# Two-layer macaron network on eight cores: scatters of token numbers moved, first expert's weights in eight pieces, the mixer's tail reordered

### Which function is being tuned?

```python
x = x + 0.5 * L0_ffn(layernorm(x))    # 8 experts, the best 2 weighted
x = x + L0_attn(layernorm(x))
x = x + 0.5 * L0_ffn(layernorm(x))
x = x + 0.5 * L1_ffn(layernorm(x))    # routed stage, first time
x = x + L1_attn(layernorm(x))         # mixer
x = x + 0.5 * L1_ffn(layernorm(x))    # routed stage, second time

# L1_attn
h = x @ in_w.T + in_b
h = silu(depthwise_conv(h, width=4))
xp = h @ xp_w.T + xp_b
a = exp(-exp(xp[..., :16])); b = silu(xp[..., 16:]) * sum(h, -1)
state = state * a_t + b_t             # scan over the tokens
out = ys @ out_w.T + out_b            # 16 -> 1024

# L1_ffn
light_out = ffn(x, w1_light, w2_light)          # 1024 -> 512 -> 1024
sel_idx = top_k(coor_descent_route(x), 1024)    # 1024 of the 2048 tokens
routed_out = ffn(x[sel_idx], w1_heavy, w2_heavy)  # 1024 -> 4096 -> 1024
out = light_out + zeros.at[sel_idx].set(routed_out)
```

### What was edited?

Token numbers: the sixteen scatters leave the loop over the first-layer blocks. Eight are issued ahead of block 4, once the chosen rows are back in SBUF (`f_sel`), eight behind block 31. The first expert's weights (2 MB, for b = 1) are loaded in eight pieces behind the second-layer blocks 8 to 15, where they were one load ahead of block 4. In the mixer the transposes of back tiles 0 to 3 come ahead of a convolution and their copies ahead of a silu. Tiles 4 to 15 use the banks 6 and 7 in turn, tiles 4 to 7 are copied by VectorE ahead of the scan, and from tile 8 on the transposes follow one output matmul later. The list of semaphore names, reordered too, is left out.

```diff
@@ -598,9 +598,12 @@
     return GS, GT, BE, W
 
 
-def moe_first_weights(g, m, ev, k):
-
-    ev.inc(g.dma_start(out=moe_views(m)[3][2], in_=m.H["L0_ffn_We"][0]), "moe_w2", (k, 0), 16)
+def moe_first_weights(g, m, ev, k, chunks=range(IC)):
+
+    first, last = chunks[0], chunks[-1]
+    part = slice(first, last + 1)
+    ev.inc(g.dma_start(out=moe_views(m)[3][2][:, part, :], in_=m.H["L0_ffn_We"][0][:, part, :]), "moe_w2",
+           (k, 0) if last == IC - 1 else (k, "chunk", last), 16)
 
 
 def moe_pool(g, m, ev, k):
@@ -1369,22 +1372,21 @@
         ev.inc(g.indirect_dma_start(
             m.gsel_h[:, :], bass.IndirectOffsetOnAxis(ap=m.SLOTI[:, t:t + 1], axis=0), m.LNX[:, t, :], None,
             bounds_check=m.last_sel, oob_is_err=False), "f_scat", (k, t), 16)
+    if k[1] == 1:
+        g.wait_ge(*ev.at("f_sel", (k, 3)))
+        scatter_numbers(g, m, ev, k, range(8))
     for hc in range(4, 32):
         g.wait_ge(*ev.at("f_m1", (k, hc - 4)))
         ev.inc(g.dma_start(out=W1[:, hc % 4, :, :], in_=m.w1pk_h[hc].rearrange("p (ic f) -> p ic f", ic=IC)),
                f"wslot_a{hc % 4}", (k, hc), 16)
-        if k[1] == 1 and hc < 4 + NT:
-            t = hc - 4
-            ev.inc(g.indirect_dma_start(
-                m.idsel_h[:, :], bass.IndirectOffsetOnAxis(ap=m.SLOTI[:, t:t + 1], axis=0), m.IDS[:, t:t + 1], None,
-                bounds_check=m.last_sel, oob_is_err=False), "f_ids", (k, t), 16)
-    if k == (0, 1):
-        g.wait_ge(*ev.at("f_m1", (k, 31)))
-        moe_first_weights(g, m, ev, (1, 0))
+    if k[1] == 1:
+        scatter_numbers(g, m, ev, k, range(8, NT))
     for j in range(4, 32):
         g.wait_ge(*(ev.at("f_m2", (k, j - 4)) if j != 19 else ev.at("f_ob", (k, 0, 7))))
         ev.inc(g.dma_start(out=W2[:, j % 4, :, :], in_=m.w2hp_h[j].rearrange("p (j f) -> p j f", j=2)),
                f"wslot_b{j % 4}", (k, j), 16)
+        if k == (0, 1) and 8 <= j < 16:
+            moe_first_weights(g, m, ev, (1, 0), range(j - 8, j - 7))
         if k[1] == 1 and j >= 24:
             last_scatter(g, m, ev, k, 0, j - 24)
         if k[1] == 0 and j >= 20:
@@ -1404,6 +1406,14 @@
     g.wait_ge(*ev.at("f_yst", (k, 15)))
     for t in range(NT):
         gather_back(g, m, ev, k, 1, t)
+
+
+def scatter_numbers(g, m, ev, k, tiles):
+
+    for t in tiles:
+        ev.inc(g.indirect_dma_start(
+            m.idsel_h[:, :], bass.IndirectOffsetOnAxis(ap=m.SLOTI[:, t:t + 1], axis=0), m.IDS[:, t:t + 1], None,
+            bounds_check=m.last_sel, oob_is_err=False), "f_ids", (k, t), 16)
 
 
 def gather_back(g, m, ev, k, half, t):
@@ -1820,6 +1830,15 @@
 BACK = [range(0, 4), range(4, 8), range(8, 10), range(10, 12), range(12, 14), range(14, 16)]
 
 
+def back_bank(t):
+
+    return 7 if t < 4 else 6 + t % 2
+
+
+def back_evac_key(t):
+    return "ln_ev1" if 4 <= t < 8 else "ln_ev0"
+
+
 def front_evac_key(t):
     return "ln_ev0" if t in EARLY_ACT else "ln_ev1"
 
@@ -1899,9 +1918,11 @@
                "m_om", (b, t, half))
 
     def back_turn(t):
-        if t > 0:
+        if 0 < t < 4:
             t_.wait_ge(*ev.at("ln_ev0", (back, t - 1)))
-        ln_group_turn_pe(t_, m, ev, back, t, 7)
+        elif t >= 6:
+            t_.wait_ge(*ev.at(back_evac_key(t - 2), (back, t - 2)))
+        ln_group_turn_pe(t_, m, ev, back, t, back_bank(t))
 
     for t in range(8):
         front_turn(t)
@@ -1923,12 +1944,12 @@
             project(0)
         if q in TILE_AT:
             early_tile(TILE_AT[q], 0)
+        if q >= 28:
+            back_turn(q - 28)
         if q >= 1:
             convolve(q - 1)
         if q in TILE_AT:
             early_tile(TILE_AT[q], 1)
-        if q >= 28:
-            back_turn(q - 28)
     convolve(31)
     t_.wait_ge(*ev.at("m_oacc", (b, 7, 1)))
     t_.wait_ge(*ev.at("ln_ev0", (back, 3)))
@@ -1944,9 +1965,9 @@
             mm = t_.matmul(m.pair[t % 3][:, ts(half, 512)], a.YSB[0:17, ts(t)], m.OWTP[:, ts(half, 512)],
                            start=True, stop=True)
         ev.inc(mm, "m_om", (b, t))
-        if t >= 12:
-            back_turn(t - 4)
-    for t in range(12, NT):
+        if t >= 13:
+            back_turn(t - 5)
+    for t in range(11, NT):
         back_turn(t)
 
 
@@ -1995,33 +2016,30 @@
         raw(q)
         if q == 0:
             front_rows(FRONT[3])
+        if q >= 28:
+            ln_group_evac(s_, m, ev, back, q - 28, 7, True)
         if q >= 1:
             silu(q - 1)
         if q == 18:
             gates(0)
         if q == 26:
             ln_group_std_act(s_, m, ev, back, BACK[0], True)
-        if q >= 29:
-            ln_group_evac(s_, m, ev, back, q - 29, 7, True)
         if 27 <= q < 31:
             ln_group_row_act(s_, m, ev, back, BACK[0], q - 27)
-    ln_group_evac(s_, m, ev, back, 3, 7, True)
     silu(31)
-    gates(1)
     ln_group_std_act(s_, m, ev, back, BACK[1], True)
     for t in BACK[1]:
         ln_group_row_act(s_, m, ev, back, BACK[1], t)
-    for t in BACK[1]:
-        ln_group_evac(s_, m, ev, back, t, 7, True)
+    gates(1)
     for group in BACK[2:]:
         ln_group_std_act(s_, m, ev, back, group, True)
         for t in group:
             ln_group_row_act(s_, m, ev, back, group, t)
-        if 10 <= group[0] < 14:
-            for t in group:
-                ln_group_evac(s_, m, ev, back, t - 2, 7, True)
+        if group[0] >= 12:
+            for t in range(group[0] - 4, group[0] - 2):
+                ln_group_evac(s_, m, ev, back, t, back_bank(t), True)
     for t in range(12, NT):
-        ln_group_evac(s_, m, ev, back, t, 7, True)
+        ln_group_evac(s_, m, ev, back, t, back_bank(t), True)
 
 
 def ssm_dve(v, m, ev, b):
@@ -2118,10 +2136,12 @@
             token_product(t)
             if t == 4:
                 ln_group_scale_dve(v, m, ev, back, BACK[0], True)
+    ln_group_scale_dve(v, m, ev, back, BACK[1], True)
     v.wait_ge(*ev.at("m_xm", (b, 1)))
     ev.inc(v.tensor_copy(out=a.XPS, in_=m.pair[3][0:80, :]), "m_xp", (b, 1))
+    for t in BACK[1]:
+        ln_group_evac(v, m, ev, back, t, back_bank(t), False)
     scan(1)
-    ln_group_scale_dve(v, m, ev, back, BACK[1], True)
     for i, group in enumerate(BACK[2:]):
         for t in group:
             v.wait_ge(*ev.at("m_om", (b, t)))
```

More of the change, by code:

```diff
@@ L57 @@
     "wslot_a0", "wslot_a1", "wslot_a2", "wslot_a3", "wslot_b0", "wslot_b1", "wslot_b2", "wslot_b3", "f_slot",
[L58 to L61, removed]
+    "f_scat", "f_sel", "f_m1", "f_m2", "f_ob", "f_yst", "f_acc", "f_back0", "f_back2", "f_back3", "f_ids", "f_back4",
+    "f_back5", "f_back6", "f_back7", "f_idx", "f_yev_a", "f_yev_v", "f_idl", "f_put", "f_bc", "f_m2l", "f_h1",
+    "f_m1l", "f_selt_a", "f_selt_v", "f_selm", "f_hh", "f_u", "f_e", "f_ln", "m_ow", "m_hm", "m_xm", "m_raw", "m_dg",
+    "m_sil", "m_cm", "m_oacc", "m_ys", "m_om", "m_owt", "m_owc", "m_xp", "m_keep", "m_ea", "m_ab",
 ]
```

### Where does the old version spend its time?

How to read it: one execution, slowest core, us unless ns; L and a number is a source line. 1 busy time by engine, 2 the same in 40 slices (tenths; PEclk the granted TensorE clock), 3 DMA queues, 4 the chain that set the end, 5 groups by cost and what they waited for, 6 DMA issues and landing times.

```text
span 6151.6 us, 71728 instructions; the slowest of 8 cores (6099.3 to 6151.6 us)
## 1 busy us (share of the span) xinstructions
PE 5301.8 (86%) x25093; PEld 2258.8 (37%) x25569; DVE 2565.0 (42%) x5088; ACT 1980.0 (32%) x2147; POOL 645.8 (10%) x879
## 2 busy tenths in 40 slices
PE   3999899888999797957899989998889998978678
PEld 2444322333444243422344433223244443433233
DVE  4435355556445602342124353555564364033600
ACT  2002277776001222441110024777740032134220
POOL 1100011000001114012120000110000011231122
PEclk9999899999999798977999989999999998989699
DMA  6841266201311124216441113650121111342073
GB/s 115 110 72 35 35 103 102 38 9 42 57 34 26 42 63 102 45 28 127 99 91 28 38 42 57 103 96 16 21 57 35 34 32 47 89 73 43 27 118 76
DMA packets 133049, 370.14 MB, mean 60 GB/s; under 512 B 40326, under 2 KB 46790, under 8 KB 124256
## 3 DMA queue, kind: packets, MB, share of 16 engines
q0 software_dynamic: 96320, 297.04, 26.9%
q1 hardware_dynamic: 36384, 68.48, 4.4%
HBM read 525.02 MB, written 75.71 MB: 98 GB/s over the span
## 4 chain that ended last, share of the span: by engine, by line
PE 69%; DVE 12%; issue 8%; ACT 5%; DMA 3%; SPq 1%; DVEq 0%; POOLq 0%; POOL 0%; another core or an unknown queue 0%; ACTq 0%
PE ps L648 26%; PE ps L1596 7%; PE ps L1582 6%; PE ps L1859 4%; PE ps L817 3%; PE ps L981 3%; DMA WBIGH<-w1pk_scr 2%; PE ps L995 2%; PE ps L996 2%; PE ps L1870 2%; ACT SCR L1034 2%; PE ps L835 2%; PE ps L890 2%; PE ps L1531 1%; PE ps L847 1%
## 5 line engine op out<-in xcount | busy, mean ns | idle before, releaser
L648 PE MATMUL ps<-SCRB,LNXT 128*128 128x512 bf16 x5008 | 1117.5, 379 | 5.9
L722 DVE SCALAR_TENSOR_TENSOR X<-ps,G,X 128x1024 f32<-128x1024 f32 x512 | 657.0, 1284 | 909.0 <-PE ps L648 905.9
L648 PEld LDWEIGHTS ps<-SCRB,LNXT 128*128 128x128 bf16 x5120 | 498.4, 98 | 592.4
L648 PE MATMUL ps<-LNXP,LNXT 128*128 128x512 bf16 x3008 | 669.0, 382 | 4.5 <-issue 1.3
L1034 ACT ACTIVATE SCR<-ps,NEGM 128x1024 bf16<-128x1024 f32 x512 | 544.2, 1112 | 203.2 <-PE ps L982 202.5
L1582 PE MATMUL ps<-LNXP,WBIGH 128*128 128x512 bf16 x2004 | 461.5, 390 | 74.9 <-DMA WBIGH<-w1pk_scr 65.9
L648 PEld LDWEIGHTS ps<-LNXP,LNXT 128*128 128x128 bf16 x3072 | 302.4, 99 | 368.1 <-issue 11.4
L1034 ACT ACTIVATE X<-ps,NEGM 128x1024 bf16<-128x1024 f32 x256 | 285.4, 1115 | 131.8 <-PE ps L982 131.3
L1582 PEld LDWEIGHTS ps<-LNXP,WBIGH 128*128 128x128 bf16 x2048 | 203.1, 100 | 332.1 <-issue 106.9
L817 PE MATMUL ps<-LNXT,POOLC 128*128 128x512 bf16 x958 | 273.1, 403 | 36.6 <-DVE MX L1057 26.0
L1034 ACT ACTIVATE INFLTM<-ps,NEGM 128x1024 bf16<-128x1024 f32 x256 | 284.3, 1110 | 0.0
(11 more groups left out here) (420 smaller groups left out, 7145.8 us busy)
## 6 DMA issues: line engine op xcount, KB each, us to landing
WBIGH<-L_attn_Wt POOLq DMA_DIRECT2D x128, 512.0 KB, 5.3
SCRB<-L_ffn_We POOLq DMA_DIRECT2D x20, 2048.0 KB, 15.5
WBIGH<-w1pk_scr POOLq DMA_DIRECT2D x128, 256.0 KB, 3.0
INFL<-w2hp_scr POOLq DMA_DIRECT2D x128, 256.0 KB, 3.0
LNXP<-L_ffn_We POOLq DMA_DIRECT2D x12, 2048.0 KB, 13.8
X<-L_attn_x SPq DMA_DIRECT2D x8, 2048.0 KB, 55.3
WBIGH<-L_attn_in_w POOLq DMA_DIRECT2D x64, 256.0 KB, 3.6
out<-X SPq DMA_DIRECT2D x8, 2048.0 KB, 33.0
```

The costliest lines, as they stand in the source:

```text
L648: mm = t_.matmul(pair[:, ts(half, 512)], m.LNXT[:, ic, ts(t)], W[(e + 2) % 3][:, ic, ts(half, 512)], start=(ic == 0), stop=(ic == IC - 1))
L722: ev.inc(v.scalar_tensor_tensor(out=x, in0=pair, scalar=m.G05[:, t, e:e + 1], in1=x, op0=ALU.mult, op1=ALU.add), "moe_acc", (k, i))
```

### How long did it take before?

| what | value |
|---|---|
| time, median of 3 runs (lowest, highest) | 6489.0 us (6350.48, 6554.86) |
| the profiled execution's own time, its span | 6153.21 us, 6151.6 us |
| spans of the 8 cores | 6099.3 to 6151.6 us |
| mean granted TensorE clock of the cores | 0.934 to 0.939 |
| busy: TensorE, VectorE, ScalarE, GpSimd | 86%, 42%, 32%, 10% of the span |
| chain that ended last: PE, DVE, issue, ACT, DMA | 69%, 12%, 8%, 5%, 3% |
| loads of first-layer blocks (L1362 and L1374), median to landing | 3.0 us |
| loads of X, stores of X, 2 MB each, median to landing | 55.3 us, 33.0 us |

### What happened to the run time?

Change in run time: -1.6%.

| | before | after |
|---|---|---|
| ratio of the times, 95% interval | | 0.9844, 0.9829 to 0.9859 |
| median of 10 runs (lowest, highest) | 6458.4 us (6167.0, 6697.0) | 6075.5 us (6065.1, 6577.4) |
| the profiled execution's own time | 6153.2 us | 6070.4 us |
| spans of the 8 cores | 6099.3 to 6151.6 us | 6053.4 to 6068.7 us |
| mean of the 8 spans | 6132.4 us | 6060.3 us |

The medians can't be compared: seven of the ten runs of before, and two of after, had the cores of a die at a lower clock, and the ratio leaves such runs out. It is 1.56%, or 96 us of the 6167 us that the other runs of before start from.

What follows compares the result with a forecast made beforehand. The prediction took TensorE to bound the kernel, waiting at three places of each half. It summed 50 us from the scatters and 36 us from the mixer to 86 us of 6489: 6403 us, range 6260 to 6480.

Steps and rivals of the forecast that it cites:

- That the first layer waits for weights, and that the scatters are why: Heavy FFN, second routed stage: first-layer matmuls lose 88 us to late weight blocks and lower clock; moving scatters gains 50.
- the mixer's term: Mixer: output matmuls, earlier transposes and two banks gain 18 us, twice, 36 us in all.
- I take its small packets to wait their turn behind the large ones: Weight queue, second routed stage: the scatter of 128 four-byte numbers between weight blocks waits behind the residual's large packets.
- That the eight early scatters may still hold block 4 back: First layer, second routed stage: scatters ahead of block 4 may delay it, one reason for counting 50 of 88 us.
- The first expert's weights in pieces I count at zero: First expert's weights, loaded in pieces: gain of zero, since no row shows them ending a wait.
- Output matmuls ahead of the transposes: Mixer's tail: output matmuls no longer stand behind four transposes, for which VectorE waited 12.72 us; 10 us gained.
- transposes ahead of a convolution: Mixer: transposes moved ahead of the convolution no longer wait 2.15 us, three times; 6 us gained.
- two banks: Mixer's last transposes: two banks in turn take some of their 1.37 us waits; 2 us gained.

### Why was the prediction right in its sum and wrong in its mechanism?

The forecast was 86 us of 6489 us, 1.3%. The kernel became 1.56% faster (ratio 0.9844, 0.9829 to 0.9859), which on the forecast's scale is 6388 us. **The main cause has two parts. The mixer is 47 us shorter in the mean of the cores, and shorter on each of them. And the scatters of four-byte rows no longer stand between the first layer's weight blocks: its matmuls fell from 155.8 to 128.6 us for the first sequence and from 133.2 to 127.1 us for the second, in the mean of the cores; less what the transposes ahead of them grew by, that is 26 us in the mean and 40 us on core 2, the slowest before.**

- **That the first layer waits for weights, and that the scatters are why: right.** The forecast read 88 us of waits and low clock on the core of the profile and counted 50 as gained. With the scatters alone moved the first layer took 130.6 and 130.8 us in the mean of the cores, nearly what it took with the whole change. What the mixer's 47 us leave of 96 us is 49 us. This agreement is partly of the metric, and partly luck: the mean of the cores gained 26 us there, core 2 gained 40 us, and the mixer's term, 11 us too small, made up for it. Core 0 waited only 25.3 us for weights before and waits 25.0 us after: it gained nothing there, and its transposes grew by 15 us.
- **The step that failed: "I take its small packets to wait their turn behind the large ones".** The reason given was the residual's traffic beside the scatters. With that traffic held back until the first layer was over and the scatters left in place, the first layer of the first sequence still took 130 to 139 us on every core, against 110.7 us undisturbed. With the traffic there and all scatters behind the last block, it took 110.8 to 115.2 us. With the scatters left between the blocks, but each row 64 bytes wide and not 4, it took 110.7 to 111.3 us, and the whole kernel 6078 us without any of the change. So the four-byte writes are what blocks the transfers, and the large packets are their victims. The DMA records of the traces say so. The scatters' own packets took some 10 to 20 ns in the mean before. The 4096-byte packets of the weight blocks took about 380 and 610 ns before (core 2, first and second sequence), 714 and 655 ns with the residual held back, and 207 and 221 ns with wide rows. Half of them took 159 ns in every case; the mean is raised by the 8 to 16% that took over 1 us, of which there was none with wide rows. The Trainium skill, "DMA: Bandwidth & Descriptors", section "Specifications", says that transfers below 512 bytes are done as a read, a change and a write. By that rule rows of 4 and of 64 bytes are alike, and here only those of 4 bytes cost anything that shows. The Trainium skill, "DMA: Bandwidth & Descriptors", section "Queues, rings and completion order", says that an engine takes turns among its rings, from packet to packet. It would be the rule behind the failed step, and no run here shows it as a cost.
- **Overlooked by the forecast: the scatters of one core also slow the other core of its pair (0 and 1, 2 and 3, 4 and 5, 6 and 7).** In the kernel before, core 7 and core 6 issue their first scatters of the first sequence at these times, each counted from its core's own start:

```profile
2831.38 0.99 POOL L1378 DMA_INDIRECT idsel_scr<-IDS,SLOTI  x1 [0.27 <-issue]
...
2844.68 0.98 POOL L1378 DMA_INDIRECT idsel_scr<-IDS,SLOTI  x1 [0.30 <-issue]
```

  The DMA packets of core 6 alone, at 2824 to 2837 and at 2838 to 2845 us, both ahead of its own first scatter:

```profile
DMA packets 1536, 3.93 MB, mean 302 GB/s; under 512 B 64, under 2 KB 64, under 8 KB 1536
...
DMA packets 56, 0.21 MB, mean 30 GB/s; under 512 B 5, under 2 KB 5, under 8 KB 56
```

  On the core that scatters first in its pair, the first 4096-byte packet of over 1.5 us starts 6.5 to 7.6 us after its first scatter, in all eight cases (four pairs, two sequences). On the other core it starts 6.3 to 8.0 us after the partner's first scatter in seven of eight cases, and in five of eight ahead of its own. So a core's loss is not of its own scatters alone, and a part of why it differs from core to core lies in when the partner scatters. How much of it is the partner's, no run shows.
- **That the eight early scatters may still hold block 4 back: right.** It landed 23 us after it was asked for, and TensorE waited 13.46 us. With all sixteen behind block 31 this wait is gone, and the first layer is 16 and 15 us shorter.
- **"The first expert's weights in pieces I count at zero": wrong, once.** No row of before showed a wait for them, but the change itself makes one: eight scatters and 2 MB ahead of the second layer's block 4. With the scatters alone moved that layer took 124.6 us in the mean in place of 115 us, with a wait of 9.9 us. In pieces it took 115 us. This is one reason why the parts alone (31 us for the scatters, 38 us for the mixer) don't sum to 96 us. In the mean of the cores they come nearer: 24 and 44 us, against 72 us in the profiles of the whole change. The rest may lie in which core is the slowest, and in intervals of 12 to 14 us either way on each part.
- **The mixer's terms: the mechanism was right, the size was a quarter too small.** Output matmuls ahead of the transposes, transposes ahead of a convolution and two banks were to gain 18 us per sequence, and gained 24. In the loop 8.5 us and not 6. In the tail 15 us and not 12: VectorE starts on the output tiles 13.1 us after the projection's end and not 23.8 us (10.7 us gained, forecast 10); its eight tiles take 33.3 and not 34.7 us; from its last tile to the next stage it is 10.4 and not 13.8 us (forecast 2, measured 3.3).
- **Not forecast: the transposes ahead of the first layer grew from 5 to 12 us on cores 0 to 3.** Behind the issue of the early scatters, VectorE (here on core 3) sits idle for something that the profile calls remote:

```profile
2817.78 0.75 DVE L1786 TENSOR_SCALAR LNXP<-ps,GAMH 128x1024 bf16<-128x1024 bf16 x1 [5.20 <-remote]
```

  With all sixteen scatters behind the last block the transposes take 6 to 8 us on these cores. But waits of this kind, up to 9.0 us, stand in the kernel before too, ahead of its first scatter of numbers (core 1). What ends them stays open.

### What carries over to other kernels?

A scatter of four-byte rows into memory can cost far more than its bytes, and it is paid by the other transfers of its core and of the core's partner. Give its rows 64 bytes: that alone, with no other part of the change, took this kernel to 6078 and 6093 us from 6166 to 6198 us on the same chip, a ratio of about 0.986 where the whole change reached 0.984. No run has it together with the shorter mixer. Failing that, keep the scatter off the stretch where weights must arrive just in time. When DMA engines are busy at low GB/s (0.60 at 63 GB/s here, 0.19 at 59 GB/s undisturbed), look for what slows the transfers and not for more bandwidth. Before a load is judged free, ask what the rest of the change will put ahead of it; and where the slowest core is the metric, read the stage on all cores.

### What did the runs show of the hardware?

- Sixteen scatters of 128 four-byte rows each among 28 blocks of 256 KB raise the mean time of the blocks' 4096-byte packets from 207 and 221 ns (wide rows) to between 380 and 714 ns. With rows of 64 bytes, 256 KB blocks land in 5.4 us (median) beside loads and stores of 2 MB, where they took 18.1 us with rows of 4 bytes.
- Such scatters slow the transfers of the other core of a pair: core 6 fell from 302 to 30 GB/s some 7 us after core 7's first scatter and ahead of its own.
- Around bursts of such scatters ScalarE and VectorE, which take no part in them, stood idle for 11.36 us and 5.20 us until something that the profile calls remote. It struck cores 0 to 3 in some profiles and cores 4 to 7 in others. That the scatters cause it is not shown: waits of this kind stand in the kernel before ahead of them.
- Where the waits for weights were gone, the granted clock was higher too: the same 512 matmuls were busy 123.97 us at 0.87 in the kernel before (501 of them recorded), and 110.83 us at 1.00 with wide rows.
